# Weighted rows of routed experts turned by TensorE with diagonals of their shares, and four smaller rearrangements of the same call

### What does this kernel compute?

```python
# layer 0: top-2 of 8 experts, plus a shared expert
probs = softmax(masked top_k(x @ gate_w, 2))
w = where(chosen, probs, 0)                       # the two shares of each token
out = sum_e swiglu(x, ew1[e], ew2[e], ew3[e]) * w[..., e]
x = x + out + swiglu(x, sw1, sw2, sw3)

# layer 1: an adapter with LayerNorm, then attention with quantized linears
z = relu(h @ Wd + bd);  y = h + z @ Wu + bu;  a = layernorm(y) * g + b
def bitlinear(x, w, g):                           # for q, k, v and the output
    n = g * x * rsqrt(mean(x * x) + 1e-6)
    scale = 127 / clip(max|n|)                    # one per token
    return (round(n * scale) / scale) @ ternary(w).T
att = softmax(causal(q k^T / sqrt(16)));  x = x + bitlinear(att v, wo, go)
# then a gathered linear layer and an fp8 linear layer
```

### What was edited?

Five things differ.

- The two picked rows of a token are no longer added on VectorE. VectorE makes diagonals of the shares (eight 128x128 per tile), for the first pair between the slot loop and the last shared expert; TensorE multiplies the picked rows by them, two products accumulated per block of 128x128, which gives the weighted sum already turned.
- `diagonals` is gone: TensorE multiplies the scale column, broadcast over 128 columns, by the identity (`spread`).
- The value rows of stream 1 are scaled by ScalarE, those of stream 0 by VectorE as before.
- The weights of the first two slots are asked for before the shared experts of the second and third tile are stored.
- In the first pair, the adapter's steps of the two streams are interleaved in another order.

```diff
 (sync engine)
             for j in (0, 1, 2):
                 sp.wait_ge(x2_ready.sem, x2_ready.at(j, 1))
                 keep(x2_dram, tile, x2_of[tile], x2_stored[tile % 2])
                 if j == 0:
...
                         sp.dma_start(expert_w[:, e, DOWN:], ...)
+                    for p in (0, 1):
+                        expert = sp.value_load(slot_expert[0:1, p:p + 1])
+                        for which in (0, 1):
+                            slot_weights_of(expert, p, which)
-            for p in (0, 1):
-                expert = sp.value_load(slot_expert[0:1, p:p + 1])
-                for which in (0, 1):
-                    slot_weights_of(expert, p, which)
 (scalar engine, attention)
+                s = streams[1]
+                act.wait_ge(pe_v.sem, pe_v.at(t, 1, 1))
+                for k in range(NS):
+                    step(0, a(s.v_rows[:, k, :, 0:HD], s.token_banks(2)[:, k, :]...,
+                              ACT.Identity, bias=col("zero"), scale=s.sm(232 + k, 1)), v_late if k == NS - 1 else None)
 (vector engine)
-            def picked(t, which=(0, 1)):
+            def share_diagonals(t, which=(0, 1)):
                 for u in which:
                     s, at = streams[u], (t * 2 + u) * NS
-                    dve.wait_ge(gathered[u].sem, gathered[u].at(t, 2 * NS * 16))
                     for c in range(2):
                         for k in range(NS):
-                            if c == 0:
-                                step(0, v.tensor_scalar(row, row, share, None, ALU.mult), wait=end)
-                            else:
-                                step(0, v.scalar_tensor_tensor(row, s.picked[1][:, k, :], share, row, ALU.mult, ALU.add),
-                                     picked_sum if end else None, wait=end)
+                            ins = v.tensor_scalar(s.share_diag[:, c * NS + k, :], w["ident"][:, :],
+                                                  shares[:, c, at + k:at + k + 1], None, ALU.mult)
-            def diagonals(t, s, at, last):
-                for k in range(NS):
-                    step(0, v.tensor_scalar(s.row_diag[:, k, :], w["ident"][:, :], s.sm(at + k, 1), None, ALU.mult), ...)
             def attention(t):
-                    diagonals(t, s, 216, diag_ready)
...
-                    diagonals(t, s, 228, diag_ready)
...
-                            picked(t + 1, (u,))
+                            share_diagonals(t + 1, (u,))
             def last_stage():
-                picked(0)
-                whole_x(0)
-                for u, s in enumerate(streams):
-                    adapter_stats(0, u, s)
-                    adapter_norm(0, u, s)
+                whole_x(0, (0,))
+                adapter_stats(0, 0, streams[0])
+                whole_x(0, (1,))
+                adapter_norm(0, 0, streams[0])
+                adapter_stats(0, 1, streams[1])
+                adapter_norm(0, 1, streams[1])
...
+            share_diagonals(0)
             shared_gates(3, range(FC))
 (tensor engine)
                 def picked_turned(u, s):
-                    pe.wait_ge(picked_sum.sem, picked_sum.at(t, 1, u))
+                    pe.wait_ge(shares_ready.sem, shares_ready.at(t, 1, u))
+                    pe.wait_ge(gathered[u].sem, gathered[u].at(t, 2 * NS * 16))
+                    if not t:
+                        pe.wait_ge(x2_ready.sem, x2_ready.at(3, 1))
                     for c in range(DC):
                         for k in range(NS):
-                            ins = nc.tensor.transpose(s.bank(c)[:, k * P:(k + 1) * P],
-                                                      s.picked[0][:, k, c * P:(c + 1) * P], w["ident"][:, :])
+                            ins = add_up(s.bank(c)[:, k * P:(k + 1) * P],
+                                         [(rows[:, k, c * P:(c + 1) * P], s.share_diag[:, n * NS + k, :])
+                                          for n, rows in enumerate(s.picked)])
+            def spread(s, at):
+                for k in range(NS):
+                    ins = mm(s.bank(2)[:, k * P:(k + 1) * P], s.sm(at + k, 1).broadcast_to([P, P]), w["ident"][:, :],
+                             start=True, stop=True)
+                ins.then_inc(pe_scale.sem, 1)
-                            mm(s.bank(2), w["ones"][:, 0:1].broadcast_to([P, P]), s.row_diag.rearrange("p s q -> p (s q)"),
-                               start=True, stop=True).then_inc(pe_scale.sem, 1)
+                            spread(s, 216)
```

More of the change, by code:

```diff
@@ L79 @@
 SLOT_STEPS, ORDER_STEPS = 20, 24
-CHAIN = {"dve_1": 254, "act_1": 56, "dve_3": 312, "act_3": 180}
+CHAIN = {"dve_1": 254, "act_1": 56, "dve_3": 226, "act_3": 186}
 PAIRS = TILES // 2
@@ L91, in __init__, with of @@
         self.sem, self.per_tile, self.before, self.given = sem, per_tile, before, 0
+    def of(self, t):
+        return self.before + t + 1
     def at(self, t, k, u=None):
@@ L225, in __init__ @@
                 self.v_rows = unit(19, 3)[:, 0:NS * NH * VW].rearrange("p (s h d) -> p s h d", s=NS, h=NH)
-                self.row_diag = unit(21).rearrange("p (s q) -> p s q", s=NS)
                 self.qk_scale_b = unit(3)
@@ L254, in __init__ @@
                 picks, first = (flat_in, 0) if u else (spare, EXPERT + 2 * OWN)
+                self.share_diag = w["w_g" if u else "w_proj"][:, :, :].rearrange("p a n -> p (a n)") \
+                    .rearrange("p (k q) -> p k q", q=P)
                 self.picked = [picks[:, at:at + 1024].rearrange("p (s d) -> p s d", s=NS) for at in (first, first + 1024)]
@@ L463, in adaln_attention_ffn @@
         gathered = [further(scattered[0], 2, 2 * NS * 16), further(scattered[1], 1, 2 * NS * 16)]
-        picked_sum = signal("picked_sum")
+        shares_ready = signal("shares_ready")
         pe_picked_t = signal("pe_picked_t")
@@ L483, in adaln_attention_ffn @@
         pe_scale = signal("pe_scale", 3)
-        diag_ready = signal("diag_ready", 3)
+        diag_ready = signal("diag_ready", 2)
         scale_ready = signal("scale_ready", 3)
@@ L491, in adaln_attention_ffn @@
         v_ready = further(ynorm_ready, TILES, 1)
+        v_late = further(rms_ready, TILES, 1)
+        ones_ready = further(pe_rms_rows, TILES, 1)
         pe_logits = signal("pe_logits", NM)
@@ L545, in period @@
         def period(sig):
-            return TILES * sig.per_tile if sig in by_tile else sig.per_tile if sig in once else 2 * sig.per_tile
-        by_tile = [picked_sum, x2_whole, adapt_stats, adapt_std, adapt_ready, rms_in, xb_ready, bottle_ready, quant_asked,
-                   quant_scaled, int_ready, int_t, diag_ready, scale_ready, q_ready, k_ready, v_ready, row_max, probs_ready,
+            return PAIRS if sig in by_pair else TILES * sig.per_tile if sig in by_tile else sig.per_tile if sig in once else 2 * sig.per_tile
+        by_pair = [v_ready, v_late]
+        by_tile = [ones_ready, x2_whole, adapt_stats, adapt_std, adapt_ready, rms_in, xb_ready, bottle_ready, quant_asked,
+                   quant_scaled, int_ready, int_t, diag_ready, scale_ready, q_ready, k_ready, row_max, probs_ready,
                    *probs_t, heads_t_ready, heads_ready, x3_ready, cat_ready, f8_ready, half_ready, out_ready]
@@ L627, in _, with slot_rows_of, slot_weights_of @@
             sp.wait_ge(slots_zeroed.sem, 16)
+            def slot_rows_of(n, p):
+                sp.dma_start(slot_rows[:, p, :], slot_in_dram[bass.ds(n, 1)].rearrange("a p d -> (a p) d")) \
+                    .then_inc(slot_rows_in[p].sem, 16)
+            def slot_weights_of(expert, p, which):
+                at = which * DC * FF
+                sp.dma_start(slot_w[p][which].rearrange("p c n -> p (c n)"),
+                             dram["expert_w"][bass.ds(expert, 1)][:, :, at:at + DC * FF].rearrange("a p n -> (a p) n")) \
+                    .then_inc(slot_w_in[p][which].sem, 16)
             for j in (0, 1, 2):
@@ L946, in slot_out_of, with bottle @@
                     .then_inc(slot_stored[q].sem, 16)
-            def bottle(t):
-                for u, s in enumerate(streams):
+            def bottle(t, which=(0, 1)):
+                for u in which:
+                    s = streams[u]
                     act.wait_ge(x2_whole.sem, x2_whole.at(t, 1, u))
@@ L959, in bottle, with deviations @@
                                   bias=s.adapt_bd[:, b:b + 1]), bottle_ready if b else None)
-            def deviations(t):
-                for u, s in enumerate(streams):
+            def deviations(t, which=(0, 1)):
+                for u in which:
+                    s = streams[u]
                     act.wait_ge(adapt_stats.sem, adapt_stats.at(t, 1, u))
@@ L999, in attention @@
                         scaled(2)
+                s = streams[1]
+                act.wait_ge(pe_v.sem, pe_v.at(t, 1, 1))
+                for k in range(NS):
+                    step(0, a(s.v_rows[:, k, :, 0:HD], s.token_banks(2)[:, k, :].rearrange("p (h d) -> p h d", h=NH),
```

(70 more changed lines are left out.)

1 line of the change is left out of this document (removed).

### What does the profiler show before the change?

The page is one execution under the profiler, slowest core; times in us unless marked ns, Lnnn a source line. Parts: engine busy times, 40 slices in busy tenths (PEclk is TensorE's granted clock), DMA queues, the critical chain, the costliest instruction groups (busy, mean ns, idle before and its releaser), DMA issues. The chain is left out here.

```text
span 1264.3 us, 17304 instructions
## 1 busy us (share of the span) xinstructions
PE 999.6 (79%) x6048; PEld 670.9 (53%) x6063; DVE 766.2 (61%) x1464; ACT 483.3 (38%) x823; POOL 70.1 (6%) x77
## 2 busy tenths in 40 slices
PE   3997695789986867899699999996358968368965
PEld 1683232364851323554399999974226746136743
DVE  5674999552936995353132332224886877977875
ACT  1313776132035772411011111111356774346772
POOL 0000000000000000007100000016200000000000
PEclk9998777889988787899799999997687999578987
DMA  7000000115030000205477777756500000200000
GB/s 253 1 1 1 1 0 1 43 58 200 1 117 0 1 0 1 83 25 204 136 235 240 233 241 235 243 187 211 133 1 1 2 1 1 66 1 2 2 1 33
DMA packets 49920, 101.01 MB, mean 80 GB/s; under 512 B 9889, under 2 KB 30274, under 8 KB 49346
## 3 DMA queue, kind: packets, MB, share of 16 engines
q1 hardware_dynamic: 40450, 83.03, 21.0%
q0 software_dynamic: 3792, 12.06, 2.7%
q10 hardware_dynamic: 5616, 5.11, 1.2%
HBM read 78.28 MB, written 21.89 MB: 79 GB/s over the span
## 5 line engine op out<-in xcount | busy, mean ns | idle before, releaser
L1875 PE MATMUL psum<-arena,w_in 128*128 128x128 f32 (+2 forms) x712 | 128.7, 340 | 14.3 <-DVE arena L1380 13.6
L1875 PEld LDWEIGHTS psum<-arena,w_in 128*128 128x128 f32 (+1 forms) x712 | 93.1, 202 | 47.1 <-issue 26.4
L1585 DVE SCALAR_TENSOR_TENSOR arena<-arena,psum 128x512 f32<-128x512 f32 x39 | 26.8, 687 | 130.9 <-ACT arena L935 130.9
L1875 PE MATMUL psum<-expert_w,arena 128*128 x312 | 73.9, 380 | 0.9 <-ACT arena L943 0.9
L943 ACT ACTIVATE arena<-psum 128x256 f32<-128x256 f32 x39 | 14.9, 383 | 123.2 <-PE psum L1875 123.2
L1875 PEld LDWEIGHTS psum<-expert_w,arena 128*128 128x128 f32 x312 | 56.3, 191 | 7.2 <-issue 1.3
L1875 PE MATMUL psum<-expert_w 128*128 128x256 f32 (+1 forms) x168 | 47.1, 435 | 9.5 <-DVE expert_w L1615 5.8
L935 ACT ACTIVATE arena<-psum 128x512 f32<-128x512 f32 x39 | 23.3, 597 | 77.5 <-PE psum L1875 77.5
L1306 DVE SCALAR_TENSOR_TENSOR arena<-zpad_a,vecs,arena 128x512 f32<-128x512 f32 (+1 forms) x54 | 37.2, 739 | 19.6 <-ACT zpad_a L845 19.6
L1875 PEld LDWEIGHTS psum<-expert_w 128*128 128x128 f32 x168 | 32.6, 197 | 21.4 <-issue 8.4
L1733 DVE TENSOR_REDUCE small_a<-psum 128x4 f32<-128x1024 f32 (+1 forms) x24 | 29.4, 1224 | 22.0 <-PE psum L2239 21.8
(11 more groups left out here) (561 smaller groups left out, 2209.2 us busy)
## 6 DMA issues: line engine op xcount, KB each, us to landing
w_in<-in_expert_w SPq DMA_DIRECT2D x40, 512.0 KB, 4.3
zpad_a<-in_expert_w SPq DMA_DIRECT2D x20, 512.0 KB, 3.7
zpad_b<-in_expert_w SPq DMA_DIRECT2D x20, 512.0 KB, 4.7
slot_in_scratch<-expert_w SPq DMA_DIRECT2D x1, 5120.0 KB, 18.7
arena<-slot_in_scratch SPq DMA_DIRECT2D x40, 128.0 KB, 3.9
slot_out_scratch<-arena ACTq DMA_DIRECT2D x39, 128.0 KB, 2.9
expert_w<-in_expert_w POOLq DMA_DIRECT2D x4, 512.0 KB, 8.5
expert_w<-in_expert_w SPq DMA_DIRECT2D x4, 512.0 KB, 5.6
```

The source lines that it names most:

```text
L1585: v.scalar_tensor_tensor(slot_h[q], slot_h[q], 1.0, psum[:, q, :], ALU.add, ALU.mult) \
L1875: ins = mm(dst, lhs, rhs, start=k == 0, stop=k == len(pairs) - 1)
```

### What were the times without the change?

| what | before |
|---|---|
| median of three runs | 1261.69 us |
| profiled execution: its own time, its span | 1266.18 us, 1264.3 us |
| TensorE matmul busy | 999.6 us (79%) |
| VectorE busy | 766.2 us (61%) |
| ScalarE busy | 483.3 us (38%) |
| mean granted TensorE clock | 0.882 of full speed |

### Faster or slower?

New time over old: 0.9865, so faster.

The changed kernel takes 1244.15 us (median of four runs, 1240.97 to 1245.43) against 1261.68 us beside it: a ratio of 0.9865, with a 95% interval of 0.9837 to 0.9893. Run again later, beside experiments 2 to 4, it took 1243.25 us against 1262.72 us (0.9854, 0.9823 to 0.9885). So it is 17.5 to 19.5 us faster.

The account below looks back on a forecast made before the run. No single engine was taken to bound the kernel; VectorE, TensorE and a few transfers take turns, each piece priced by its wait. Terms 5 + 4 + 1.5 + 7 + 1.5 + 1 gave 20 us, so 1242 us, range 1236 to 1249 us.

Parts of the forecast that it names:

- The forecast of 1242 us: Whole kernel: 20 us gained, 1242 us, range 1236 to 1249 us; chance of faster 0.95.
- the first slots: Start of the slot loop: token rows land about 5 us sooner with weights asked for earlier, and the loop keeps that.
- the second hand-over: First pair's attention loop: diagonals fit mostly VectorE's slack, about 3.5 us gained; stream 1's longer products lose about 2 us.
- the output scale: Output projection: no longer making its diagonals gives 1 to 2 us at the end, summed as 1.5 us.
- the values: Value rows moved to ScalarE: saves about 1 us.
- First hand-over: After the last shared expert: stream 0's share products start without waiting for VectorE's work on stream 1; some 4 us gained.
- Diagonals of q and k: q and k of both pairs: their scale diagonals lie on VectorE's chain; removing them gains 7 us.
- The way to the other side: TensorE's lower clock makes products about 8 us per tile, scattered rows bound first slots; about 1266 us, chance of slower 0.02.

Follow-up runs that it names:

- experiments 2 to 4: Changed kernel with one part back each: first slots' weights late, 1251.96 us; scales' diagonals on VectorE, 1249.72 us; picked rows' sums on VectorE, 1243.68 us.

### Why was the prediction right, and which of its steps were not?

The measured gain of 17.5 us (19.5 us when run again) has no single cause. Three pieces that stood one behind another were taken off the path: the first slots' token rows no longer land behind 2 MB of weights, VectorE no longer makes diagonals of the quantization scales, and it no longer weights and adds the experts' rows. With the slots' first weights asked for late again, the changed kernel took 1251.96 instead of 1243.25 us: 8.7 us, of which 6.4 us show in the stretch ahead of the first slot. With the scales' diagonals back on VectorE it took 1249.72 us: 6.5 us. And with the products of the shares as the only change, the kernel before took 1253.93 instead of 1262.91 us: 7 to 9 us. These don't add up exactly, as the unchanged stretch ahead of the sort differed by up to 6.5 us from trace to trace, and as one part of the change works against another.

In the steps below, streams 0 and 1 are the two tiles of 512 tokens that run side by side, and two such pairs follow one another. A hand-over is where a pair's experts' rows are weighted, turned and added to x.

- **The forecast of 1242 us** came out within its range, and its sum of 20 us was near. That is in part luck: terms that were too small (the first slots, the second hand-over) and too large (the output scale, the values) evened out.
- **First slots, 5 us, since the rows land sooner when the weights are asked for earlier.** Right, a little small. TensorE's idle time ahead of them fell from 10.95 to 4.80 us. The token rows were issued 3.4 us behind the store and landed 6.1 us later; now they land after 2.95 us, with the weights gone ahead. The Trainium skill, "DMA: Bandwidth & Descriptors", section "Queues, rings and completion order", says that on each DMA engine the descriptors of a queue are consumed in ring order; the later landing of rows issued behind 2 MB of weights agrees.
- **First hand-over, 4 us, since stream 0's products need not wait for VectorE's sums.** Near in size: 2.9 us in the first trace and 3.5 us in the second. The price of a tile's products was right (3.8 us for 3.9). The step that it lacked is the new order of the adapter's steps, which it did not price: VectorE now waits for the matmuls of stream 0's statistics before it adds stream 1's finished products to x. From the last shared sum to the first quantization product, products in the old order took 31.9 us, products in the new order 33.3 to 34.0, VectorE's sums in the new order 34.5, and the kernel before 36.8. The products alone are worth 4.9 us there, and the new order gives 1.4 to 2.1 us of it back. Most of that goes with TensorE's clock: waiting for stream 1's x it idles 3.26 us, and then runs eight adapter matmuls in 3.2 to 3.5 us that take 1.89 us in the old order, and VectorE waits 2.3 to 2.5 us for those behind them.
- **Second hand-over, 3.5 us won in the first pair's attention loop and 2 us lost to the longer products of stream 1.** The first part held: 3.0 us came back with VectorE's sums. The loss didn't come, and this step failed. From the addition to stream 0's x to that of stream 1's took 6.9 us instead of 6.7 in the changed kernel. The products are 2 us longer than the transposes (3.73 against 1.74 us), but TensorE, busy later, idled 3.08 instead of 5.78 us ahead of the adapter's first matmuls, and ran them in 1.99 instead of 3.78 us, at a granted clock of 1.00 instead of 0.50 (2.4 and 1.2 GHz). The step priced the products, and not what their work does for the matmuls behind them. This isn't so in every run: in two of six traces with products (one with the scales' diagonals on VectorE, one with the old order and values) the clock rose later, and the distance was 8.6 us. With the old order and values the next stretch then took it back: from the first pair's output product to the second pair's first maximum took 96.4 us there and 96.2 us in the changed kernel.
- **Diagonals of q and k, 7 us off VectorE's chain, of the output scale, 1.5 us.** Right for q and k: VectorE waits for nobody in that stretch, so each group of four, 0.87 us, is paid. With all diagonals back, the first pair took 3.3 to 4.5 us more up to its first maximum, and from the first pair's output product to the second pair's first maximum it took 3.4 us more. The output scale was over-priced: the last stretch took 0.5 us more. The kernel as a whole took 6.5 us more by the medians. The stretches behind the sort took 9.3 us more in the trace, but 2.8 us of these lie in the second pair's attention loop at a lower clock, as in a trace without these diagonals.
- **Value rows of stream 1 on ScalarE, 1 us.** Wrong: nothing. From VectorE's first value row to its first maximum took 3.50 us before, 3.53 after, and 3.54 with the values back on VectorE. The maximum waits for TensorE's logits, and stream 1's scaling fitted in that wait: VectorE idled 1.87 us just ahead of the maximum in the changed kernel, 0.18 us before.
- **The way to the other side** was a TensorE at its lower clock, with products of 8 us on the path, and first slots bound by the scattered rows. TensorE had idled only 1.57 us when VectorE released the products of the first pair, they took 3.81 us per tile, and the granted clock of the hand-over was higher than before, as the next two lines show. And the first slots were bound by the weights: 8.7 us came back with the weights late.

The view of busy time by stretch, of the kernel before: the stretch, its length, the busy time of TensorE, its weight loads, VectorE, ScalarE and GpSimd with their counts, TensorE's granted clock as a share of full speed, then the DMA share and GB/s.

```profile
865.00:902.00 37.00, 16.10 (x81) 13.63 (x80) 22.69 (x54) 10.16 (x24) 20.11 (x19) 0.73 0.53 161
```

The same view of the changed kernel:

```profile
855.00:889.00 34.00, 20.36 (x128) 17.78 (x128) 16.41 (x37) 10.31 (x25) 18.52 (x19) 0.88 0.57 184
```

VectorE's 22.69 us became 16.41 and TensorE's 16.10 became 20.36, in a stretch 3 us shorter: work went to the engine that had been waiting, and its clock went from 0.73 to 0.88.

What stays open: how much the products earn inside the full change. With VectorE's sums back and the new order kept, the trace from the sort on was 3.3 to 4.7 us longer, while the median was 1243.68 us, 0.4 us over the changed kernel. The trace's figure lies within what the runs scatter.

### What carries over to other kernels?

If a sum of scaled rows is turned by a matmul anyway, diagonals of the scales made ahead of time let the matmul scale, add and turn at once, and only the late operand is waited for. When two streams are reordered, look at whose finished result is then left lying: an order that is right for slow sums can be wrong for fast ones, so test it again after the other change (with VectorE's sums the first hand-over took 36.8 us in the old order and 34.5 in the new, with the products 31.9 and 33.3 to 34.0). And a small transfer that starts a loop should not be issued behind megabytes that could have gone earlier.

### What was not expected of the hardware?

- An f32 product of 128x128 costs TensorE 1.8 times a transpose of the same block: 16 (32 recorded matmuls) in 3.74 us in the changed kernel, or 0.233 us each, against 8 in 1.04 us in the kernel before, or 0.130 us each, both at a granted clock of 1.00. The Trainium skill, "TensorE: Matmul & The Clock Gate", section "Terms", puts transpose mode at four times the speed for FP32; here the measurement decides. The two rows, from the kernel before and from the changed kernel:

```profile
1037.17 1.04 PE L2158 MATMUL psum<-ident,expert_w 128*128 128x128 f32 x8
1015.49 3.74 PE L1886 MATMUL psum<-w_proj,expert_w 128*128 128x128 f32 x32
```

- Four small matmuls, recorded as eight instructions, that spread a scale column cost what one matmul over 512 columns cost: 1.11 against 1.08 us in the first pair's output projection. Dropping the diagonals was free on TensorE there.
- The same program ahead of the sort took from 544.8 to 551.3 us in eight traces. From 470 us to the sort the granted clock was 0.82 to 0.88; the shortest had 0.88 and the longest 0.82, though in between the times don't follow it.
